# Local attention over 64 tokens: array quarters for the scores, and the exponential head by head from PSUM

## What was changed

The 64-token attention gets a class of its own, `Paired`, and an unrolled program. Rotation goes ahead of normalisation (VectorE multiplies q and k by the cosine and sine tables straight from PSUM, GpSimd adds and then scales). Scores are computed for each 64-token block against its own and the prior block, in four quarters of the TensorE array (two heads by two blocks), with the mask put down first in four pieces. VectorE gives the negated maximum, and ScalarE takes one exponential per head from PSUM, with that maximum as bias and the row sum as second output. Values are shifted by 64 tokens by a DMA within SBUF instead of by ScalarE copies.

```diff
+        def pe_scores(pe, n):
+            done(pe, s.s_exp, n - 1)
+            done(pe, s.s_q_copied, n)
+            done(pe, s.s_k_copied, n)
+            for i in range(2):
+                kind = 2 if i == 0 and n % TILES == 0 else i
+                for p in range(2):
+                    rows = slice(HD * p, HD * (p + 1))
+                    nc.tensor.matmul(ps[W * i:W * (i + 1), 5 + p, :], m.ident_bf[rows, rows], s.mask[rows, kind:kind + 1, :].to_broadcast([HD, 4, P]),
+                                     start=True, stop=True, skip_group_check=True)
+            for c in range(4):
+                for i in range(2):
...
+                    for p in range(2):
+                        rows = slice(HD * p, HD * (p + 1))
+                        keys = s.kt[rows, at:at + 2 * step].rearrange("p (s x) -> p s x", s=2)[:, :, 0:W]
+                        mm = nc.tensor.matmul(ps[W * i:W * (i + 1), 5 + p, P * c:P * (c + 1)], s.qt[rows, c, W * i:W * (i + 1)], keys,
+                                              start=False, stop=True, skip_group_check=True)
...
-        def act_exp(act, n, k):
-            act.wait_ge(s.s_less_maxima, after(n))
-            nc.scalar.activation(s.e[:, k % 2, :, :], s.e[:, k % 2, :, :], ACT.Exp).then_inc(s.s_exp, 1)
+        def act_exp(act, n):
+            done(act, s.s_maxima, n)
+            done(act, s.s_weights_transposed, n - 2)
+            done(act, s.s_reciprocals, n - 1)
+            for h in range(GH):
+                c, p = h // 2, h % 2
+                ins = nc.scalar.activation(s.e[:, n % 2, h, :], p_s[:, p, c, :], ACT.Exp, bias=s.mx[:, 4 * p + c:4 * p + c + 1],
+                                           accum_out=s.den[:, h:h + 1])
+            ins.then_inc(s.s_exp, 1)
...
-            nc.vector.reduce_max(s.mx[:, :], scores, AX_X).then_inc(s.s_maxima, 1)
...
-            nc.vector.tensor_tensor(s.e[:, k % 2, :, :], scores, s.mx[:, :].unsqueeze(2).to_broadcast([P, GH, P]), ALU.subtract).then_inc(s.s_less_maxima, 1)
...
-            nc.vector.reduce_sum(s.den[:, :], s.e[:, k % 2, :, :], AX_X).then_inc(s.s_weights_summed, 1)
...
+        def dve_maxima(dve, n):
+            done(dve, s.s_scores, n)
+            done(dve, s.s_exp, n - 1)
+            nc.vector.tensor_reduce(s.mx[:, :].rearrange("p (b c) -> p b c", b=2), p_s, AX_X, ALU.max, negate=True).then_inc(s.s_maxima, 1)
...
+        def pool_rotate(pool, n):
...
+            nc.gpsimd.tensor_tensor(flat(s.qkr[:, n % 2, :, :]), flat(s.cos[:, :, :]), flat(s.sin[:, :, :]), ALU.add).then_inc(s.s_rotated, 1)
+        def pool_normalise(pool, n):
...
+            nc.gpsimd.tensor_tensor(qk, qk, s.rinv[:, :].unsqueeze(2).to_broadcast([P, 2 * GH, HD]), ALU.mult).then_inc(s.s_normalised, 1)
...
+            @block.tensor
+            def _(pe):
+                for i in range(-2, UNITS + 3):
+                    unit(pe_v, pe, i)
+                    unit(pe_transpose_weights, pe, i - 2)
+                    unit(pe_project_out, pe, i - 3)
+                    unit(pe_values, pe, i - 2)
+                    unit(pe_transpose, pe, i)
+                    unit(pe_qk, pe, i + 2)
+                    unit(pe_scores, pe, i)
+            @block.scalar
+            def _(act):
+                act.preload_act_table_set("natural_log_exp_and_others")
+                for i in range(-2, UNITS + 2):
+                    unit(act_squares, act, i + 1)
+                    unit(act_guess, act, i)
+                    unit(act_v, act, i)
+                    unit(act_stage, act, i + 2)
+                    unit(act_weights, act, i - 2)
+                    unit(act_exp, act, i - 1)
+                    unit(act_qk, act, i)
+                    unit(act_out, act, i - 2)
+            @block.vector
+            def _(dve):
+                for i in range(-2, UNITS + 2):
+                    unit(dve_maxima, dve, i)
+                    unit(dve_rope, dve, i + 2)
+                    unit(dve_add, dve, i - 2)
+                    unit(dve_sums, dve, i + 2)
+                    unit(dve_reciprocals, dve, i)
+            @block.gpsimd
+            def _(pool):
+                for i in range(UNITS + 2):
+                    unit(pool_normalise, pool, i - 1)
+                    unit(pool_rotate, pool, i)
+                    unit(pool_clamp, pool, i)
+                    unit(pool_divide, pool, i - 2)
+                    unit(pool_newton, pool, i)
```

More of the change, by code:

```diff
@@ L386, in phase @@
         m.phase_end()
-class Windowed:
+class Tables:
     U = 4
@@ L1328, in _, with __init__, phase, flat @@
                     unit(pool_clamp, pool, i + 1)
+        m.phase_end()
+class Paired:
+    U = 4
+    G = 1
+    NT = 3
+    W = 64
+    def __init__(self, m, att):
+        self.m, self.att = m, att
+        sb, sem = m.sb, m.sem
+        top = att.tables_end
+        self.kt, top = m.carve(top, [P, 2048])
+        self.vt, top = m.carve(top, [P, self.U, GW])
+        self.vs, top = m.carve(top, [P, 2, GW])
+        self.h, at = m.carve(0, [P, self.NT, P])
+        self.sq, at = m.carve(at, [P, 2 * GW])
+        self.cos, at = m.carve(at, [P, 2, GW])
+        self.sin, at = m.carve(at, [P, 2, GW])
+        self.qkr, at = m.carve(at, [P, 2, 2, GW])
+        self.qt, at = m.carve(at, [P, 4, P])
+        self.e, at = m.carve(at, [P, 2, GH, P])
+        self.et, at = m.carve(at, [P, GH, P])
+        self.ot, at = m.carve(at, [P, 4, P])
+        assert at <= SCRATCH
+        self.ssq, self.lnv, self.y0, self.t1, self.t2, self.t3, self.rinv = att.ssq, att.lnv, att.y0, att.t1, att.t2, att.t3, att.rinv
+        self.mx, self.den, self.rden = att.mx, att.den, att.rden
+        self.mask = att.mask_p[:, :, :].rearrange("p t d -> p (t d)")[:, 0:3 * P].rearrange("p (k t) -> p k t", k=3)
+        self.s_tile_staged = sem("pair_tile_staged")
+        self.s_projected = sem("pair_q_k_projected")
+        self.s_squared = sem("pair_squared")
+        self.s_cos = sem("pair_cos")
+        self.s_roped = sem("pair_roped")
+        self.s_squares_summed = sem("pair_squares_summed")
+        self.s_sums_clamped = sem("pair_sums_clamped")
+        self.s_sums_ln = sem("pair_sums_ln")
+        self.s_guess = sem("pair_guess")
+        self.s_newton1 = sem("pair_newton1")
+        self.s_newton2 = sem("pair_newton2")
+        self.s_newton3 = sem("pair_newton3")
+        self.s_inverse = sem("pair_inverse")
+        self.s_rotated = sem("pair_rotated")
+        self.s_normalised = sem("pair_normalised")
+        self.s_transposed = sem("pair_q_k_transposed")
+        self.s_q_copied = sem("pair_q_copied")
+        self.s_k_copied = sem("pair_k_copied")
+        self.s_scores = sem("pair_scores")
+        self.s_maxima = sem("pair_maxima")
+        self.s_exp = sem("pair_exp")
+        self.s_reciprocals = sem("pair_reciprocals")
+        self.s_weights_divided = sem("pair_weights_divided")
+        self.s_weights_transposed = sem("pair_weights_transposed")
+        self.s_weights_copied = sem("pair_weights_copied")
+        self.s_v_projected = sem("pair_v_projected")
+        self.s_v_copied = sem("pair_v_copied")
+        self.s_v_shifted = [sem(f"pair_v_shifted{i}") for i in range(2)]
+        self.s_values_weighted = sem("pair_values_weighted")
+        self.s_output_copied = sem("pair_output_copied")
+        self.s_output_projected = sem("pair_output_projected")
+        self.s_output_added = sem("pair_output_added")
+    def phase(self, sp_work=None):
+        nc, m, s, att = self.m.nc, self.m, self, self.att
+        U, G, NT, W = self.U, self.G, self.NT, self.W
+        UNITS = SEQS * TILES
+        H2 = HD // 2
+        SHIFTS = 16 * 2
+        ps = m.psum
+        p_qk, p_v, p_qt, p_kt = ps[:, 0:2, :], ps[:, 2, :], ps[:, 3, :], ps[:, 4, :]
+        p_wo, p_ot = ps[:, 3, 0:P], ps[:, 2, :]
+        p_s = ps[:, 5:7, :].rearrange("p b (c t) -> p b c t", t=P)
+        def flat(ap):
+            return ap.rearrange("p h t -> p (h t)")
+        def done(eng, sem, n):
+            if n >= 0:
+                eng.wait_ge(sem, n + 1)
+        def no_later(n):
+            return min(n, UNITS - 1)
+        def shifted(eng, n):
+            if n >= 0:
+                eng.wait_ge(s.s_v_shifted[n % 2], SHIFTS * (n // 2 + 1))
+        def k_place(n, block):
+            b = (2 * n + block) % 4
+            return 512 * (b % 2) + 256 * (b // 2)
+        def pe_qk(pe, n):
+            done(pe, s.s_tile_staged, n)
+            done(pe, s.s_squared, n - 1)
+            done(pe, s.s_roped, n - 1)
+            for side in range(2):
+                at = side * GW
+                mm = nc.tensor.matmul(ps[:, side, :], s.h[:, n % NT, :], att.wqkv[:, at:at + GW], start=True, stop=True, skip_group_check=True)
+            mm.then_inc(s.s_projected, 1)
+        def pe_transpose(pe, n):
+            done(pe, s.s_normalised, n)
+            done(pe, s.s_q_copied, n - 1)
+            done(pe, s.s_k_copied, n - 1)
+            done(pe, s.s_output_added, n - 3)
+            done(pe, s.s_weights_copied, n - 2)
```

(183 more changed lines are left out.)

386 lines of the change are left out of this document (15 added, 371 removed).

## The program it belongs to

```python
def local_attention(q, k, v):                 # 8 heads of 64, WINDOW = 64
    bq = q.reshape(b, h, w, WINDOW, d) * QK_SCALE
    bk, bv = look_around(k), look_around(v)   # own block and the one before: 128 keys
    sim = jnp.einsum('bhwid,bhwjd->bhwij', bq, bk)
    mask = (i < j) | (i > j + WINDOW) | (j == -1)
    sim = jnp.where(mask, -jnp.finfo(sim.dtype).max, sim)
    attn = jax.nn.softmax(sim, axis=-1)
    return jnp.einsum('bhwij,bhwjd->bhwid', attn, bv)

def attn_layer(x, wqkv, qs, ksc, wo):
    h = shift_token(x)
    q, k, v = split(h @ wqkv)                 # heads of 64
    q, k = l2norm(q) * qs, l2norm(k) * ksc
    q, k = rotary_xpos(q, k)
    return x + local_attention(q, k, v) @ wo
```

## Baseline

| | before |
|---|---|
| median time of 3 runs | 5806.18 us (5803.2 to 5810.18) |
| profiled execution, its time | 5802.89 us |
| profiled execution, its span | 5801.1 us |
| granted TensorE clock, mean share of full speed | 0.947 |
| PE busy | 5121.4 us (88%) |
| DVE busy | 3881.1 us (67%) |
| ACT busy | 3591.2 us (62%) |
| POOL busy | 3063.2 us (53%) |

### Its profile

How to read it: one execution, slowest core, us unless ns; L and a number is a source line. 1 busy time by engine, 2 the same in 40 slices (tenths; PEclk the granted TensorE clock), 3 DMA queues, 4 the chain that set the end, 5 groups by cost and what they waited for, 6 DMA issues and landing times. The chain is left out here.

```text
span 5801.1 us, 199092 instructions
## 1 busy us (share of the span) xinstructions
PE 5121.4 (88%) x78922; PEld 3310.7 (57%) x78922; DVE 3881.1 (67%) x6073; ACT 3591.2 (62%) x8150; POOL 3063.2 (53%) x3879
## 2 busy tenths in 40 slices
PE   3888889988998899989998999889987778888888
PEld 1333466665666466646664666556664346654665
DVE  2777677755775577647773777467753558866884
ACT  2566667755776477647773777467752336654663
POOL 0000078845885488728881888368840026634661
PEclk7899999999999999999998999999998789999999
DMA  2101111111111011101110111111110010000000
GB/s 88 30 24 29 44 36 39 38 33 28 38 38 42 20 38 39 34 27 38 38 39 24 37 38 38 29 34 38 39 36 21 0 39 0 0 8 4 0 0 37
DMA packets 156323, 174.61 MB, mean 30 GB/s; under 512 B 47663, under 2 KB 117196, under 8 KB 153932
## 3 DMA queue, kind: packets, MB, share of 16 engines
q1 hardware_dynamic: 155468, 162.75, 10.3%
HBM read 45.00 MB, written 8.39 MB: 9 GB/s over the span
## 5 line engine op out<-in xcount | busy, mean ns | idle before, releaser
L1244 POOL TENSOR_TENSOR arena<-arena 128x1024 f32<-128x1024 f32 x384 | 905.2, 2357 | 622.7 <-DVE arena L1178 367.0
L1162 ACT ACTIVATE arena<-psum 64x256 f32<-64x256 f32 x1536 | 580.3, 378 | 402.9 <-PE psum L1080 389.6
L1002 PE MATMUL psum<-arena 128*128 128x512 f32 x1536 | 747.8, 610 | 77.2 <-ACT arena L1107 53.8
L1250 POOL TENSOR_TENSOR arena<-arena,att_rinv 128x1024 f32<-128x1024 f32 x384 | 730.8, 1903 | 30.0
L493 POOL TENSOR_TENSOR arena<-arena,att_scale_qk 128x352 f32<-128x352 f32 x80 | 71.2, 930 | 1229.1 <-PEq L2175 594.4
L1193 DVE TENSOR_REDUCE att_mx<-psum 128x8 f32<-128x512 f32 x384 | 265.6, 692 | 643.8 <-PE psum L1043 643.8
L1174 DVE TENSOR_TENSOR arena<-psum,arena 128x1024 f32<-128x1024 f32 x384 | 466.7, 1215 | 101.8 <-ACT arena L1113 101.8
L1178 DVE TENSOR_TENSOR arena<-psum,arena 128x512 f32<-128x512 f32 x768 | 491.1, 681 | 0.0
L1080 PEld LDWEIGHTS psum<-arena 64*64 64x64 f32 x24576 | 400.0, 136 | 157.6 <-issue 157.4
L342 PE MATMUL psum<-hn,ffn_w 128*114 (+3 forms) x972 | 452.5, 617 | 32.0 <-ACT L360 32.0
L1089 PE MATMUL psum<-arena 128*128 128x128 f32 x3072 | 456.8, 293 | 19.9 <-ACT arena L1162 19.9
(11 more groups left out here) (220 smaller groups left out, 11408.5 us busy)
## 6 DMA issues: line engine op xcount, KB each, us to landing
arena<-arena SPq DMA_DIRECT2D x768, 64.0 KB, 2.0
arena<-arena SPq DMA_DIRECT2D x1536, 32.0 KB, 2.2
arena<-parts SPq DMA_DIRECT2D x384, 32.0 KB
arena<-in_L_wqkv SPq DMA_DIRECT2D x7, 1536.0 KB, 7.3
xres<-xa SPq DMA_DIRECT2D x32, 256.0 KB, 2.3
parts<-arena SPq DMA_DIRECT2D x16, 384.0 KB, 2.9
arena<-in_L_wo SPq DMA_DIRECT2D x7, 512.0 KB, 7.1
arena<-in_rope_L SPq DMA_DIRECT2D x2, 1408.0 KB, 6.3
```

Source lines behind the costliest of these rows:

```text
L1002: mm = nc.tensor.matmul(ps[:, side, :], s.h[:, tile % NT, :], att.wqkv[:, at:at + GW], start=True, stop=True, skip_group_check=True)
L1162: ins = nc.scalar.activation(dst, src, ACT.Copy)
L1244: nc.gpsimd.tensor_tensor(flat(s.qkr[:, n % 2, :, :]), flat(s.cos[:, :, :]), flat(s.sin[:, :, :]), ALU.add).then_inc(s.s_rotated, 1)
L1250: nc.gpsimd.tensor_tensor(qk, qk, s.rinv[:, :].unsqueeze(2).to_broadcast([P, 2 * GH, HD]), ALU.mult).then_inc(s.s_normalised, 1)
```

## Expected

The prediction took TensorE and VectorE together to bound the 64-token attention before, and ScalarE after. Tiles falling from 12.5 to 9.3 us, 64 times, save 205 us, giving 5605 us, in 5535 to 5680 us.

## On the chip

New time over old: 0.9601, so faster.

| | before | after |
|---|---|---|
| median time | 5804.69 us (4 runs, 5794.97 to 5810.18) | 5572.19 us (4 runs, 5564.61 to 5578.62) |
| ratio to before | | 0.9601, 95% interval 0.9581 to 0.962 |
| profiled execution, its span | 5801.1 us | 5565.8 us |
| granted TensorE clock, mean | 0.947 | 0.945 |

The account below looks back on a forecast made before the run.

Parts of the forecast that it names:

- TensorE and VectorE, each 87% busy, set it together: 64-token attention before: both busy about 87% of a 12.5 us tile set the pace; shortening one alone would gain little.
- VectorE about 5.5 us per tile: 64-token attention after: VectorE falls from 10.8 us per tile to about 5.5, three 1024-element passes, two of 512, small work.
- TensorE some 8: 64-token attention after: TensorE falls from 10.8 us per tile to some 8, through scores in four array quarters.
- GpSimd under 8.1: 64-token attention after: GpSimd trades k's rotation for one addition and one scaling, staying below 8.1 us per tile.
- ScalarE 7.4 to 9.4: 64-token attention after: ScalarE keeps about 5.4 us per tile and gains eight exponentials of 2 to 4 us in all.
- Scores in four array quarters: TensorE's score products per tile: estimated at one microsecond, since the 32-token attention does its own in 0.85 us.
- 0.25 to 0.5 us per head: ScalarE's exponential of 128 columns, perhaps with a separate row-sum read: 0.25 to 0.5 us each, 2 to 4 in all.
- The danger that was named: Exponential with row sum costs about 0.95 us; ScalarE alone needs 13 us per tile, kernel 5840 us; slower given 0.03.
- ScalarE's load, 7.4 to 9.4 us with the eight exponentials: 64-token attention after: ScalarE becomes the pace setter at 7.4 to 9.4 us per tile.
- (12.5 - 9.3) x 64 = 205 us: Saving over the 64-token attention, run twice for 32 tiles: tile falls from 12.5 to 9.3 us, 205 us in all.
- The 9.3 us: Expected tile of the 64-token attention after the change: ScalarE's 7.4 to 9.4 us, with waits between the engines.
- The 12.5 us: Tile of the 64-token attention before: two windows of 397 and 403 us, 800 / 64 = 12.5 us.

## Review

### Why the prediction was right, and where it was not

The forecast was 5605 us in 5535 to 5680 us, and the kernel took 5572 us. **The main cause of the gain is the restructured tile around the exponential, not the exponential.** With the old exponential put back into the new structure the kernel took 5612.8 us, a ratio of 0.9664 where the whole change has 0.9601, so 195 of the 232 us remain without it. In that run VectorE is busy for 7.5 us per tile instead of 10.5, TensorE for 8.0 instead of 10.5, and a tile takes 9.34 us instead of 12.02. TensorE's share is the scores: masks and products filled 3.75 us of its order per tile before and fill 1.21 us now. VectorE's share is the normalisation (1.23 us) and the last addition of the rotation (1.10 us), which went to GpSimd, and the cosine and sine passes, which take 2.5 us for q and k together where they took 3.3 for q alone. That both shares were needed follows from the runs on the kernel before, below; neither share was run alone within the new structure. With the new exponential alone in the old structure the kernel took 5908.2 us, 107 us more than the kernel before.

*What set the pace before.* The step said that TensorE and VectorE, each 87% busy, set it together and that shortening one alone would gain little. That is wrong for the kernel before: VectorE set it. Leaving out the prior block's scores, 1.4 us of TensorE's busy time per tile (87.4% of 12.02 us before, 75.5% of 12.03 us then), changed nothing (ratio 0.9994). Leaving out q's sine terms, 1.5 us of VectorE's busy time per tile, gave 70 us. VectorE's own order is a closed circle of 12.02 us, its work and 1.06 us of waiting for an inverse norm made from its own sums. The step is right in its conclusion: with VectorE relieved that way the tile stopped at 10.9 us with TensorE 95% busy and VectorE waiting for it twice per tile, so a tile below that needed both engines relieved, and the change does both.

*What the engines have to do after.* The steps gave VectorE about 5.5 us per tile, TensorE some 8, GpSimd under 8.1, ScalarE 7.4 to 9.4. By the busy shares of a steady stretch times 8.64 us they are 5.1, 8.0, 7.3 and 7.8 us. Scores in four array quarters were estimated at one microsecond for the products and took 1.07.

*The price of the exponential.* The step gave 0.25 to 0.5 us per head, and perhaps a separate read of the row sum. There is such a read, an instruction of 218 ns beside an exponential of 378 ns, but the two overlap with their neighbours: eight heads start 0.34 to 0.36 us apart and take 2.8 us in all. The danger that was named, 0.95 us per head, did not come. The Trainium skill, "ScalarE: Activation LUTs", section "What ACT_TABLE_LOAD costs", gives an instruction with a pointer bias 280 ns and 0.833 ns per element, which would be an estimated 387 ns for 128; the trace agrees with 378.

*What sets the pace after.* The step said that ScalarE's load, 7.4 to 9.4 us with the eight exponentials, would set the pace. That failed: with the score products and their masks issued twice, 1.09 us more of TensorE per tile, the kernel took 5644.4 us, and 64 x 1.09 = 70 us account for the added 72. ScalarE's wait for TensorE grew by the same 1.08 us. The pace is a circle over both engines: v on TensorE, copies of v and of the weights on ScalarE with two copies between them that stage the tokens of a later tile, then values, transposes, projections and scores on TensorE, with a stop of 0.59 us where TensorE waits for ScalarE's copies. With the staging moved ahead of the copy of v the tile fell from 8.63 to 8.39 us and the kernel took 5555.8 us.

*The size.* The saving was put at (12.5 - 9.3) x 64 = 205 us. Both terms were off, and the errors offset each other in part, which is luck. The 9.3 us were ScalarE's load with waits added; the tile is 8.64, by the circle over two engines, so 0.66 us too much. The 12.5 us were stage windows divided by 32 tiles, with filling and draining in them; a steady tile took 12.02. (12.02 - 8.64) x 64 = 216 us of the 232 are steady tiles. The remaining 16 us lie in the ends of the stages: from the first sum of squares of one layer to that of the next the kernel before took 5254.37 - 4730.70 = 523.7 us, and from the first maxima of one layer to those of the next the changed one takes 5152.60 - 4746.00 = 406.6 us, 117 us less, of which 32 x 3.38 = 108 are steady tiles. What in the ends became shorter was not taken apart.

*Why the exponential gains in one structure and loses in the other.* In the old one the scores lie in the PSUM banks of the next tile's transposes, so the transposes wait for the end of eight exponentials instead of one subtraction: 2.37 us of idle TensorE per tile instead of 0.56. In that run TensorE's granted clock also fell to 0.50 in 11 of 24 tiles, which then took 14.5 us on average instead of 12.9: of the 107 us lost, an estimated 58 are the circle through the exponentials and 47 the lower clock. In the new one the scores have two banks of their own, and no idle time of TensorE in the steady tiles ends with the exponential. What it brings there, 37 us, comes from VectorE's order: without the subtraction the addition of the output comes 1.2 us earlier and frees the bank that the transposes of q and k need; with the subtraction back, TensorE waited 0.78 us for it. This is read from the trace of that run; the addition was not moved by itself.

### What to carry to other kernels

Two engines that are equally busy need not both set the pace: look in each one's timeline for the circle in which it waits for nothing but results of its own work, and try taking work off one at a time. Before an operation is made to hold a PSUM buffer for longer, ask which other engine needs that bank next; the same fused exponential was worth 37 us with banks of its own and cost 107 us with shared ones, nearly half of that through the clock that fell. Where no engine is full, a short instruction behind long ones (here an addition of 0.28 us) can be what another engine waits for.

### What the runs showed of the hardware

ScalarE's row sum is an instruction of its own (ACTIVATION_READ_ACCUMULATOR, 218 ns), and an exponential of 128 columns with it costs 0.34 to 0.36 us in a row, not the 378 + 218 ns of the two records.

TensorE's clock fell in the run with the new exponential in the old structure. In every tile TensorE stood idle for 2.37 to 2.45 us, waiting for the exponentials. After it the granted clock was at 0.50 (1.2 GHz) in 11 of 24 tiles and at 1.00 (2.4 GHz) in the other 13, after waits just as long, so the length of the wait alone did not decide it. In the run without the prior block's scores, where TensorE's longest stop is 1.34 us, the clock stayed at 1.00. Windows in a tile of the first kind and in one of the second (length, busy us and instructions of PE, PEld, DVE, ACT and POOL, granted clock, DMA share, GB/s):

```profile
4896.20:4898.00 1.80, 1.80 (x5) 0.29 (x5) 1.07 (x1) 1.72 (x4) 1.53 (x3) 0.50 0.00 0
...
4908.90:4910.00 1.10, 1.10 (x9) 1.09 (x10) 0.09 (x1) 1.07 (x5) 0.00 (x0) 1.00 0.00 0
```

The tile at the lower clock pays 1.79 - 1.06 = 0.7 us for the transposes and 1.91 - 1.02 = 0.9 us for v. Together that is the 1.6 us by which such a tile is longer than the others, 14.5 against 12.9 us on average. Over all 24 tiles it comes to 0.7 us per tile, which covers the 0.6 us by which that run's tile came out longer than expected.

Four array quarters gave the score products about four times the rate of products that fill the array: 32 products of 128 columns in quarters (L1014) take 1.07 us together, and 8 products of 128 columns with the whole array (L1054, the output projection) take 1.06 us. The Trainium skill, "TensorEngine Tiling (Array Packing)", section "Overview", has four independent tiles of 64x64; the trace agrees, since by these two times products of different quarters run at the same time.
